# Reordering the prologue of a two-layer attention and FiLM kernel: value bias sum before the first keys, FiLM product after the first queries

## The edit

Only the prologue and step 0 are touched.

- Loads: query weight and value weight come right behind the first x; all four FiLM quarters and the output weight come behind the moves of the first x, then the other vectors. The fourth FiLM quarter goes to `vtmp`, which is free once the mask transposes are done, and no longer waits for the first FiLM product.
- TensorE: before the first keys it does the bias sums of key, query and value weight, and no FiLM half. Then four key tiles, four query tiles, FiLM half 0, the bound of the output weight, FiLM half 1, value tiles 0 to 2, the bound of the FiLM rows, value tile 3.
- ScalarE takes the absolute values of query weight (ahead of the first x) and value weight; the split of the query weight comes ahead of the second x. `film_abs` moves from between key and query work to between `v_hi(2)` and `v_hi(3)`.
- VectorE follows: `row_bound(WQ)`, `weight_shift(WQ)` and `weight_scale(WQ)` go ahead of the first key maximum, and FiLM reads go behind the queries.

```diff
--- before.py
+++ after.py
@@ -111,7 +111,7 @@
 
         stage = {"yh": yh[:, :, :], "xr": xr[1][:, :, :],
                  "hT": hT[:, :, :, :].rearrange("p a k n -> p (a k n)").bitcast(F32).rearrange("p (k n) -> p k n", k=NC)}
-        quarters = ((stage["yh"], stage["hT"], stage["xr"], stage["yh"]), (raw(1), raw(2), raw(3), raw(1)))
+        quarters = ((stage["yh"], stage["hT"], stage["xr"], vtmp), (raw(1), raw(2), raw(3), raw(1)))
         weights = ((raw(0), raw(1), raw(2), raw(3)), (raw(1), raw(2), raw(3), raw(WK, 0)))
         qrow = qT[:, :, :, :].rearrange("p a k n -> p (a k n)").bitcast(F32).rearrange("p (k n) -> p k n", k=NC)
         brow = ([qrow[0:1, m, :] for m in range(3)], [raw(0)[0:1, m + 1, :] for m in range(3)])
@@ -257,7 +257,7 @@
 
             def load_film(q):
                 if q == 3:
-                    sp.wait_ge(pe_film, 1)
+                    sp.wait_ge(pe_masks, 1)
                 sp.dma_start(quarter(0, q), w[0][4].rearrange("(k p) n -> p k n", p=P)[:, :, 256 * q:256 * q + 256]).then_inc(s_film[0][q], 16)
 
             def load_weight(m):
@@ -271,13 +271,13 @@
             sp.dma_start(gb[0:B, :, :].rearrange("p a n -> p (a n)"), cond).then_inc(s_cond, 16)
             for t in range(NT):
                 sp.dma_start(xin[0][:, t, :], x_rows[0][:, t, :]).then_inc(s_x0[t] if t < NT - 1 else s_x, 16)
+            load_weight(WQ)
+            bias_row(WQ, "bq", s_bc)
             sp.dma_start(vtmp[0:B, 0, :].bitcast(I32), mask0).then_inc(s_small, 16)
             sp.dma_start(vtmp[0:B, 1, :], mask1).then_inc(s_small, 16)
             norm_rows(1, s_rows1)
-            load_film(0)
-            load_film(1)
-            load_weight(WQ)
-            bias_row(WQ, "bq", s_bc)
+            load_weight(WV)
+            bias_row(WV, "bv", s_bv)
 
             def x_move(w, t, side):
                 n0 = count(sp, 4 * w + t + 1)
@@ -372,10 +372,12 @@
 
                 v = u - 1
                 if Bu is None:
-                    for t in range(NT):
-                        x_move(1, t, 1)
+                    x_move(1, 0, 1)
+                    x_move(1, 1, 1)
+                    load_mask(1, *N)
+                    x_move(1, 2, 1)
+                    x_move(1, 3, 1)
                     load_x(2, 0, *N2)
-                    load_mask(1, *N)
                     key_move(0, 0)
                     key_move(0, 1)
                     query_move(0, 0)
@@ -434,13 +436,11 @@
             for t in range(NT):
                 x_move(0, t, 0)
             sp.dma_start(xin[1][:, :, :], x_rows[1]).then_inc(s_x, 16)
-            load_weight(WV)
-            bias_row(WV, "bv", s_bv)
-            load_film(2)
+            for q in range(4):
+                load_film(q)
+            load_weight(WO)
             sp.wait_ge(pe_pro, 2)
             film_vectors(0)
-            load_film(3)
-            load_weight(WO)
             sp.dma_start(bo[:, :], vec[0]["bo"].rearrange("(a n) -> a n", a=1).to_broadcast((P, D))).then_inc(s_bo, 16)
 
             def plain_step(u):
@@ -568,11 +568,11 @@
                     pool.wait_ge(s_bo, 16)
                     for t in range(NT):
                         residual(0, 0, t)
-                    x_lo(1, 2)
-                    x_lo(1, 3)
                     mask_add(1, 0)
                     value_scales()
                     weight_lo(0, WV)
+                    x_lo(1, 2)
+                    x_lo(1, 3)
                     for t in range(NT):
                         query_norm(t)
                         query_lo(t)
@@ -773,24 +773,21 @@
                         extra[name]()
 
                 if Bu is None:
+                    split_weight(0, WQ)
+                    for c in range(NC):
+                        key_exp(c)
                     x_next(0)
                     x_next(1)
-                    key_exp(0)
-                    split_weight(0, WQ)
-                    x_next(2)
-                    x_next(3)
-                    key_exp(1)
-                    weight_abs(WO)
-                    key_exp(2)
-                    key_exp(3)
+                    query_exp(0)
                     split_weight(0, WV)
                     scale_weight(0, WV)
                     k_hi(0)
-                    query_exp(0)
                     k_hi(1)
-                    film_abs()
                     query_exp(1)
+                    x_next(2)
+                    x_next(3)
                     k_hi(2)
+                    weight_abs(WO)
                     q_hi(0)
                     k_hi(3)
                     query_exp(2)
@@ -799,9 +796,10 @@
                     v_hi(0)
                     v_hi(1)
                     q_hi(2)
+                    q_hi(3)
                     v_hi(2)
+                    film_abs()
                     v_hi(3)
-                    q_hi(3)
                     split_weight(0, WO)
                     scale_weight(0, WO)
                     return
@@ -895,11 +893,12 @@
             nc.scalar.activation(th[0:B, :, :].rearrange("p a n -> p (a n)"), gb[0:B, :, :].rearrange("p a n -> p (a n)"),
                                  ACT.Tanh, scale=0.5).then_inc(act_pro, 1)
             weight_abs(WK)
+            weight_abs(WQ)
             for t in range(NT):
                 x_norm(0, 0, t)
                 x_hi(0, t)
             split_weight(0, WK)
-            weight_abs(WQ)
+            weight_abs(WV)
 
             def film_early(q):
                 act.wait_ge(dve_wlo, 2)
@@ -985,11 +984,7 @@
 
             def row_bound(m):
 
-                if m == WV:
-                    dve.wait_ge(s_w[0][m], 16)
-                    link(nc.vector.tensor_reduce(kam[:, m, :], wraw(0, m), AX.X, ALU.max, apply_absolute_value=True))
-                else:
-                    dve.wait_ge(act_abs, (WK, WQ, WO).index(m) + 1)
+                dve.wait_ge(act_abs, m + 1)
                 if m < WO:
                     g = cols[:, G:G + NC]
                     link(tt(kam[:, m, :], kam[:, m, :], g, ALU.mult))
@@ -1229,48 +1224,55 @@
 
                 if Bu is None:
                     key_max(0)
+                    row_bound(WV)
+                    spread_max(0, WV)
+                    weight_shift(0, WV)
+                    weight_lo(0, WQ)
+                    key_max(1)
                     for t in range(NT):
                         x_stats(1, 1, t)
                     x_mean(1)
-                    row_bound(WV)
-                    all_masked(0, 0)
-                    weight_shift(0, WQ)
-                    weight_scale(0, WQ)
-                    query_constants(0)
-                    spread_max(0, WV)
-                    weight_lo(0, WQ)
-                    key_max(1)
-                    weight_shift(0, WV)
                     key_max(2)
                     key_max(3)
+                    all_masked(0, 0)
+                    embedding()
+                    value_tables()
+                    query_max(0)
+                    query_shift(0)
+                    key_sum()
                     weight_scale(0, WV)
-                    key_sum()
+                    value_constants(0)
+                    query_max(1)
+                    query_shift(1)
+                    k_lo(0)
+                    k_lo(1)
+                    query_total(0)
+                    query_part(0)
+                    query_factor(0)
+                    query_total(1)
+                    query_max(2)
+                    query_part(1)
+                    query_shift(2)
+                    query_factor(1)
+                    k_lo(2)
                     row_bound(WO)
                     spread_max(0, WO)
-                    value_constants(0)
-                    film_read(0, 0)
-                    film_read(0, 1)
-                    weight_scale(0, WO)
-                    query_max(0)
-                    query_shift(0)
-                    film_rows_first(0)
-                    k_lo(0)
-                    query_after(1)
-                    film_rows_second(0)
-                    spread_max(0, FILM)
-                    k_lo(1)
-                    query_after(2)
-                    k_lo(2)
                     query_after(3)
-                    v_lo(0)
                     k_lo(3)
-                    v_lo(1)
                     query_total(3)
                     query_part(3)
                     query_factor(3)
-                    film_scale(0)
+                    weight_scale(0, WO)
+                    film_read(0, 0)
+                    film_read(0, 1)
+                    film_rows_first(0)
+                    v_lo(0)
+                    v_lo(1)
+                    film_rows_second(0)
+                    spread_max(0, FILM)
                     v_lo(2)
                     v_lo(3)
+                    film_scale(0)
                     all_masked(1, 1)
                     output_constant(0)
                     return
@@ -1423,22 +1425,23 @@
```

(40 more changed lines are left out.)

## The program it belongs to

```python
xn = layernorm(x) * g + lnb
q, k, v = xn @ Wq + bq, xn @ Wk + bk, xn @ Wv + bv      # 512 x 512 weights
k = mask(k); v = mask(v)
q = softmax(q, axis=head_dim); k = softmax(k, axis=sequence)
attn = k^T v                 # per head
y = q attn
scale, shift = split(silu(cond) @ W_film + b_film)      # 16 x 1024 times 1024 x 1024
h = layernorm(y) * (1 + scale) + shift
out = x + silu(h) @ Wo + bo
```

## Baseline

| what | value |
|---|---|
| median of 3 runs | 1628.39 us (1625.61 to 1630.17) |
| profiled execution, its own time | 1626.06 us |
| span in the profile | 1622.7 us |
| PE busy | 1571.9 us, 97% of the span |
| DVE, POOL, ACT busy | 83%, 65%, 50% |
| PE busy in 0 to 150 us | 131.83 us |
| PE's granted clock, 20-25, 25-30, 30-35 us | 0.97, 0.69, 1.00 |
| first keys start, last values tile ends | 25.25 us, 80.08 us |

### Its profile

How to read it: one execution, slowest core, us unless ns; L and a number is a source line. 1 busy time by engine, 2 the same in 40 slices (tenths; PEclk the granted TensorE clock), 3 DMA queues, 4 the chain that set the end, 5 groups by cost and what they waited for, 6 DMA issues and landing times.

```text
span 1622.7 us, 29080 instructions
## 1 busy us (share of the span) xinstructions
PE 1571.9 (97%) x9442; PEld 799.0 (49%) x9442; DVE 1347.7 (83%) x2588; ACT 818.4 (50%) x1460; POOL 1047.4 (65%) x1089
## 2 busy tenths in 40 slices
PE   7899999989999999999989999999999999999998
PEld 3445544544445544455544555555455555545554
DVE  6988887788887978988889888888888888888876
ACT  4665445434554435565545644445555544455532
POOL 3676665556665656767767766666766666667644
PEclk9999999999999999999999999999999999999999
DMA  9556876567855767666786666767666666666555
GB/s 293 113 113 152 205 165 148 131 166 172 167 127 137 159 127 158 132 146 144 156 174 128 147 156 150 161 147 164 136 148 149 155 160 150 148 151 143 122 110 143
DMA packets 598655, 245.66 MB, mean 151 GB/s; under 512 B 544822, under 2 KB 553030, under 8 KB 598556
## 3 DMA queue, kind: packets, MB, share of 16 engines
q1 hardware_dynamic: 591756, 234.98, 65.0%
q10 hardware_dynamic: 6800, 9.44, 1.9%
HBM read 76.44 MB, written 33.69 MB: 68 GB/s over the span
## 4 chain that ended last, share of the span: by engine, by line
PE 67%; DVE 15%; issue 5%; POOL 5%; SPq 4%; DMA 3%; ACT 1%; DVEq 0%; POOLq 0%; ACTq 0%
PE ps L1559 57%; PE ps L1606 4%; PE ps L1626 4%; DVE yh L1152 2%; SPq L309 2%; POOL xr L481 1%; DVE yh L1210 1%; SPq L299 1%; DVE qf L1183 1%; DVE ybs L1133 1%; POOL qf L481 1%; DVE Vs L1214 1%; DMA x_mid<-xr 1%; DVE rq L1188 1%; PE ps L1531 1%
## 5 line engine op out<-in xcount | busy, mean ns | idle before, releaser
L1559 PE MATMUL ps<-wsp,xT 128*128 128x512 f16 x3072 | 677.9, 380 | 16.2 <-DVE Vs L1214 12.4
L1559 PEld LDWEIGHTS ps<-wsp,xT 128*128 128x128 f16 x3072 | 296.5, 98 | 372.4 <-DVE Vs L1214 22.2
L1559 PE MATMUL ps<-xT,wsp 128*128 128x512 f16 x1536 | 355.5, 381 | 2.7 <-DMA xT<-khl 2.7
L1559 PE MATMUL ps<-wsp,hT 128*128 128x512 f16 x1536 | 337.6, 379 | 3.2 <-DMA hT<-hhl 3.0
L481 POOL TENSOR_TENSOR xr<-xin,bo 128x512 f32<-128x512 f32 x128 | 160.3, 1283 | 165.7 <-DMA x_mid<-xr 78.6
L705 ACT ACTIVATE kf<-kf,nkmax 128x512 f32<-128x512 f32 x128 | 91.8, 717 | 327.9 <-DVE nkmax L1128 327.8
L1559 PEld LDWEIGHTS ps<-wsp,hT 128*128 128x128 f16 x1536 | 149.8, 98 | 185.1 <-DMA hT<-hhl 4.5
L1559 PEld LDWEIGHTS ps<-xT,wsp 128*128 128x128 f16 x1536 | 147.1, 98 | 164.5 <-issue 7.9
L481 POOL TENSOR_TENSOR qf<-qf,rq 128x512 f32<-128x512 f32 x128 | 171.5, 1340 | 75.1 <-DVE rq L1198 75.1
L481 POOL TENSOR_TENSOR qhl<-qf,qhl 128x512 f16<-128x512 f32 x126 | 150.2, 1192 | 101.1 <-ACT qhl L765 101.1
L481 POOL TENSOR_TENSOR xh<-xh 128x512 f16<-128x512 f32 x126 | 154.3, 1225 | 84.2 <-ACT xh L697 84.1
(11 more groups left out here) (149 smaller groups left out, 2014.0 us busy)
## 6 DMA issues: line engine op xcount, KB each, us to landing
gb<-film_rows SPq DMA_DIRECT2D x32, 512.0 KB, 4.6
x_mid<-xr SPq DMA_DIRECT2D x64, 256.0 KB, 5.0
xin<-x_mid SPq DMA_DIRECT2D x16, 1024.0 KB, 5.5
out<-xr SPq DMA_DIRECT2D x64, 256.0 KB, 4.4
xin<-in_x SPq DMA_DIRECT2D x15, 1024.0 KB, 5.3
madd<-in_mask_BxS_ik SPq DMA_DIRECT2D x16, 256.0 KB, 3.8
wsp<-in_L_cond_W_emb ACTq DMA_DIRECT2D x4, 1024.0 KB, 6.1
madd<-in_mask_BxSx_fk SPq DMA_DIRECT2D x16, 256.0 KB, 3.4
```

What stands on the lines that cost most here:

```text
L1559: last = mm(ps[:, into, :], stationary(a, k), moving(b, k), start=(n == 0), stop=(n == 11))
```

## On the chip

New time over old: 1.0063, so slower.

| | kernel before | changed kernel |
|---|---|---|
| median | 1627.0 us (1624.66 to 1630.17, 4 runs) | 1637.97 us (1636.99 to 1638.29, 4 runs) |
| ratio, 95% interval | 1 | 1.0063 (1.0045 to 1.0081) |
| span in the profile | 1622.7 us | 1635.0 us |
| PE busy, mean granted clock | 1571.9 us, 0.996 | 1580.2 us, 0.991 |
| first keys start | 25.25 us | 27.37 us |

What follows compares the result with a forecast made beforehand. TensorE was taken to bound the kernel, held up in the prologue by what feeds it. The terms -8 + 1 + 3 + 1.5 + 3.9 + 1.4 gave +2.8 us: 1631 us, no change by the 0.3% bound, range 1624 to 1636 us.

Steps and rivals of the forecast that it cites:

- The old waits and the lowered clock on the first keys go, about 8 us: Prologue and step 0: of four TensorE waits (7.3 us) and 1.4 us of slow first key tile, about 8 us go.
- ScalarE's absolute values ahead of the first x: Prologue: ScalarE's absolute values of the query weight, now ahead of the first x, delay the first keys by 1 us.
- 3 us of wait before the first query tile, 1.5 us before the second: Step 0: first query tile waits 3 us for the query weight's low half, second 1.5 us more for its bank.
- The bound of the film rows stands in front of value tile 3, 3.9 us: Step 0: TensorE stands 3.9 us at this bound, whose input needs film_abs, after value tile 2's high half on ScalarE.
- No wait at the bound of the output weight: Step 0, TensorE's list between the two film halves: the sum has no term for a wait at this bound.
- One lowered clock, 1.4 us: Prologue and step 0: a lowered TensorE clock after one of the new waits costs 1.4 us again.
- Slower, near 1636 us, if the clock fell after both long waits and the late film rows held up the first y tiles: Step 0 into step 1: under these conditions slower by more than 0.3%, at about 1636 us; chance of slower 0.24.
- Later steps carry the difference along: After step 0: later steps keep their order and carry along the sum of +2.8 us.

## Afterwards

### Why the prediction was wrong

The main cause: in step 0 TensorE stood 6.15 us in front of the bound of the output weight and 5.79 us in front of the bound of the film rows, and ran behind both at a lowered clock, which cost 2.6 us in a film quarter and 2.6 us in value tile 3. (A bound is one small matmul that spreads a weight's largest entry, and it waits for ScalarE and VectorE.) These 17 us are more than the waits that the new order took away, and the first attention came 12.6 us later. Both bounds wait for engines that the new order made late. With both bounds moved behind ready work, the first key tiles moved ahead in the DMA queue and `film_abs` one place earlier on ScalarE, the kernel took 1627.63 us, 0.999 of the kernel before (0.9975 to 1.0005), where the changed kernel stood at 1.0063 (1637.97 us). Neither half did that alone. With the bounds moved alone it took 1637.32 us (1.0046): 11.96 us of wait only went to two matmul banks. With the two feed moves alone it took 1635.93 us (1.005). With `film_abs` moved further, behind value tile 0, and the bounds in place it took 1630.89 us (1.0022), and the wait at the film bound fell from 5.79 to 1.51 us.

Point by point:

- *The old waits and the lowered clock on the first keys go, about 8 us.* Right: the four waits of 7.3 us and the 1.4 us on the first key tile were gone. The first keys started 2.1 us later, not 1, and not for the reason given, ScalarE's absolute values ahead of the first x: TensorE ran into the keys from its own bias sums without a wait. The value weight's bias sum, new ahead of the keys, stood behind a wait of 1.35 us and took 5.29 us and not 3.6, at a granted clock of 0.66. These 1.7 us come and go with the same order of work: in four executions of edited kernels with this front the sum took 3.60 us and the keys started at 25.50 to 25.86 us. What decides it stays open.
- *3 us of wait before the first query tile, 1.5 us before the second.* The first was 0 and the second 1.03 us. The term was taken from a low half of the query weight that had taken 4.77 us; in the new order it took 2.73 us. Part of the 0 is owed to the late keys: where they started at 25.50 to 25.86 us, the first query tile waited 0.79 to 0.88 us.
- *The bound of the film rows stands in front of value tile 3, 3.9 us.* The right mechanism, too small: 5.79 us. The sum took film_abs as held only by value tile 2's high half. In fact ScalarE was late before that, by 3.10 us of wait for GpSimd's query tile 3. VectorE was as late: it had the film rows only at 83.6 us, because it had waited 10.13 us for an exponent that stood behind ScalarE's 7.18 us wait for the first key transpose. With the key moves ahead of tiles 2 and 3 of the second x, and film_abs behind value tile 0, the wait was 1.51 us.
- *No wait at the bound of the output weight.* This is the step that failed worst: it was left out of the sum. TensorE reached this bound at 56.7 us, while ScalarE took that weight's absolute values only from 58.84 us on, after the value weight's split, two key tiles, an exponent, half of the second x and a third key tile. It cost 6.15 us, and 2.6 us of clock behind it. Some 0.9 us of the wait is a spread that took 1.20 us on VectorE; in two runs where it took 0.34 and 0.28 us the wait was 5.08 and 5.02 us.
- *One lowered clock, 1.4 us.* It fell behind both waits at the bounds, and cost 2.6 us each time: the same film product took 634 ns a matmul at the median there, and 379 ns elsewhere. The price varies: behind a wait of 6.23 us, in the run with `film_abs` behind value tile 0, the film product took 4.91 us, 1.3 more than 3.62. The waits of 1.32 and 1.92 us in the kernel before had left the tile behind them at 2.75 us.
- *Slower, near 1636 us, if the clock fell after both long waits and the late film rows held up the first y tiles.* Half of this came: the clock fell behind two long waits, but the first of them stood at the output weight's bound and not at a query tile. The first y tile of step 1 waited 1.39 us (0.47 before) and began right behind VectorE's last piece of the attention (ended 102.00 us, y from 102.10); no wait for film rows shows.
- *Later steps carry the difference along.* Right. Between 100 and 160 us of the changed kernel TensorE was busy 56.41 us, and 56.08 us in the same work of the kernel before, 88 to 148 us; 12.6 us at the first attention became 12.3 us at the end. This does not hold for every edit: from the first attention to the end the profiled executions of all kernels took 1538.0 to 1543.9 us.

The sum then reads: 8.7 us of old waits and clock gone; 1.4 + 1.0 us of small new waits and 1.7 us on the bias sum; 11.9 us at the bounds and 5.8 us on what follows them (0.6 of it the bounds themselves). That makes +13.1 us, against 12.55 us measured at the first key tile of step 1; the rest is the start (0.26 us later first matmul, 0.54 us shorter wait for the key weight, a 0.20 us wait gone), and 0.1 us is unexplained.

The Trainium skill, "TensorE: Matmul & The Clock Gate", section "Architectural detail: the array is 16× 32×32, not 1× 128×128", has ScalarE and VectorE as strict first-in, first-out queues, and of TensorE's queue it says that weight loads may be pulled ahead of matmuls. By that rule a ready value tile can't pass a bound that waits, and the trace agrees: in the changed kernel value tile 3's bank was free at 84.2 us, when VectorE ended the low half of value tile 0, and the tile started at 87.51 us, behind the bound at 86.92. The same page of the Trainium skill, section "HAM oscillation — how this bites in real kernels", says that idle gaps between bursts of matmuls make the next burst run cold; the trace agrees, with 6.22 us in place of 3.62 behind a gap of 6.15 us.

What stays open: the inputs of the output weight's bound were never made early with the bound in place, so what this bound costs by itself is read from the timeline, not from a run. The further move of `film_abs` was not run together with the moved bounds either.

### What to carry to other kernels

When a block of work moves in one engine's list, follow every small instruction in that list that waits on other engines, and ask for each input which entries stand ahead of it in every queue on the way; a tiny matmul (0.5 us of work here) can hold up ready ones for 6 us. Look at both ends of such a chain: moving the waiter alone passed the wait on to the next buffers (11.96 us at two banks, where 11.94 had stood at the bounds). Count a long wait on TensorE with the clock that it costs behind it, here 1.3 to 2.6 us more for waits of 5.0 to 6.2 us at the first bound. And compare profiles only from where they agree: two executions of the same front differed by 1.8 us at the first keys, before any edited instruction.

### What the runs showed that was not expected

- Moving the output weight's bound as well as the film rows' bound put the first attention later, 93.53 us against 89.65 us with the film rows' bound alone: waits of 5.08 and 3.42 us became 7.92 and 4.04 us, and both tiles behind them ran slowly (4.75 and 5.30 us against 2.75). ScalarE was later too, at 73.49 us and not 71.42 with the exponent of query tile 2, behind a wait of 8.50 us and not 7.09 for the first key transpose; why that transpose came later was not looked into.
- Small VectorE operations took twice as long beside GpSimd's. In the changed kernel the three film products of 16x512 took these times, one behind the other, while GpSimd ran from 79.86 to 82.85 us:

```profile
79.70 0.68 DVE L1052 TENSOR_TENSOR th<-gb,th 16x512 f32<-16x512 f32 x1
80.41 1.53 DVE L1053 TENSOR_TENSOR th<-gb,th 16x512 f32<-16x512 f32 x1
81.87 1.52 DVE L1054 TENSOR_TENSOR th<-th,gb 16x512 f32<-16x512 f32 x1
```
```profile
79.86 1.54 POOL L481 TENSOR_TENSOR qhl<-qf,qhl 128x512 f16<-128x512 f32 x1 [2.93 <-ACT qhl L765]
81.36 1.49 POOL L481 TENSOR_TENSOR qf<-qf,rq 128x512 f32<-128x512 f32 x1
```

The first began before GpSimd's and took 0.68 us, the other two 1.5 us. GpSimd's two took 1.54 and 1.49 us, where most such products took 1.15 and 1.05 us in this trace. With the first key tiles ahead in the DMA queue the same three film products ran while GpSimd was idle (69.1 to 77.8 us) and took 0.68, 0.68 and 0.67 us. The 1.7 us on VectorE hardly counted at the film bound, as ScalarE's list was free for `film_abs` 0.4 us after VectorE's rows were there.
